# Token rows of the residual taken from the v matmuls and added on VectorE

**Profiler page.** How to read it: one execution, slowest core, us unless ns; L and a number is a source line. 1 busy time by engine, 2 the same in 40 slices (tenths; PEclk the granted TensorE clock), 3 DMA queues, 4 the chain that set the end, 5 groups by cost and what they waited for, 6 DMA issues and landing times.

```text
span 150.2 us, 6400 instructions
## 1 busy us (share of the span) xinstructions
PE 127.5 (85%) x2772; PEld 113.5 (76%) x2772; DVE 108.3 (72%) x338; ACT 83.8 (56%) x198; POOL 42.5 (28%) x63
## 2 busy tenths in 40 slices
PE   6996699999996999998696698997999399899740
PEld 2395599998985989987585687975899299789630
DVE  1395640797799198699994959999785987578641
ACT  3485652699596465897843917784425333606400
POOL 0000092539450500232300000333033303834810
PEclk9999999999998699999999869999999999999995
DMA  4999940000000000000000000000000000202012
GB/s 134 419 416 406 419 189 0 4 4 0 13 4 4 0 4 4 4 4 4 4 4 4 7 0 4 4 7 0 4 0 2 0 4 2 70 0 74 32 43 74
DMA packets 3054, 8.92 MB, mean 59 GB/s; under 512 B 336, under 2 KB 1488, under 8 KB 3024
## 3 DMA queue, kind: packets, MB, share of 16 engines
q1 hardware_dynamic: 2736, 7.70, 13.2%
q10 hardware_dynamic: 288, 0.79, 1.4%
HBM read 7.43 MB, written 1.05 MB: 56 GB/s over the span
## 4 chain that ended last, share of the span: by engine, by line
PE 63%; DVE 20%; issue 8%; ACT 3%; POOL 3%; POOLq 0%; DVEq 0%; ACTq 0%
PE bank L713 56%; POOL split_lo L250 2%; DVE x_f L490 2%; DVE rs_y L482 2%; PE bank L840 2%; PE bank L841 2%; DVE row_max L644 1%; DVE sc L646 1%; DVE rs_t L479 1%; ACT x_f L335 1%; DVE x_f L520 1%; DVE rs_t L476 1%; DVE o_norm L620 1%; PE bank L869 1%; PE bank L894 1%
## 5 line engine op out<-in xcount | busy, mean ns | idle before, releaser
L250 POOL TENSOR_TENSOR split_lo<-x_f,split_hi 128x256 fp32r<-128x256 f32 x36 | 26.1, 748 | 61.8 <-ACT split_hi L303 61.8
L303 ACT ACTIVATE split_hi<-x_f 128x256 fp32r<-128x256 f32 (+2 forms) x29 | 15.9, 556 | 6.8 <-DVE x_f L490 4.0
L335 ACT ACTIVATE x_f<-bank 128x256 f32<-128x256 f32 x24 | 8.9, 384 | 18.3 <-PE bank L713 18.2
L713 PE MATMUL bank<-h1T_hi,gate_hi 128*128 128x256 f32 x48 | 13.0, 293 | 3.3 <-DVE h1T_lo L563 2.6
L490 DVE TENSOR_TENSOR x_f<-x_f,bank 128x256 f32<-128x256 f32 x24 | 9.9, 417 | 6.2 <-ACT x_f L335 5.7
L713 PE MATMUL bank<-tok_w_hi,split_hi 128*128 128x256 f32 x48 | 12.5, 296 | 2.0 <-POOL split_lo L250 1.9
L713 PE MATMUL bank<-v_all,wx 32*32 32x16 f32 x1024 | 10.5, 180 | 3.6 <-ACT wx L303 2.1
L713 PEld LDWEIGHTS bank<-v_all,wx 32*32 32x32 f32 x1024 | 9.5, 104 | 5.0 <-ACT wx L303 2.5
L713 PE MATMUL bank<-wqkv_hi,hT_hi 128*128 128x512 f32 (+1 forms) x32 | 11.5, 358 | 1.5 <-DVE hT_lo L556 1.5
L713 PE MATMUL bank<-h1T_hi,up_hi 128*128 128x256 f32 x48 | 12.5, 282 | 0.0
L713 PE MATMUL bank<-h1T_lo,up_hi 128*128 128x256 f32 x48 | 12.5, 281 | 0.0
(11 more groups left out here) (108 smaller groups left out, 358.4 us busy)
## 6 DMA issues: line engine op xcount, KB each, us to landing
x_f<-in_x SPq DMA_DIRECT2D x3, 768.0 KB, 8.6
out_tokens<-x_f SPq DMA_DIRECT2D x8, 128.0 KB, 1.7
raw<-in_tok_w ACTq DMA_DIRECT2D x2, 384.0 KB, 5.6
x_f<-in_x SPq DMA_DIRECT2D x2, 384.0 KB, 5.4
raw<-in_wqkv SPq DMA_DIRECT2D x1, 768.0 KB, 7.5
raw<-in_w_gate SPq DMA_DIRECT2D x1, 768.0 KB, 7.4
raw<-in_w_up SPq DMA_DIRECT2D x1, 768.0 KB, 8.7
raw<-in_w_down SPq DMA_DIRECT2D x1, 768.0 KB, 6.9
```

The costliest lines, as they stand in the source:

```text
L250: return nc.gpsimd.tensor_tensor(dst, a, b, ALU.subtract)
L303: return nc.scalar.activation(dst, src, ACT.Copy, **kw)
L335: nc.scalar.activation(silu_sb[:, n % 2, :], hidden_ps(n)[:, 0:chunk], ACT.Silu, scale=WEIGHT_SCALE).then_inc(silu_done, 1)
L713: return nc.tensor.matmul(dst, a, b, start=first, stop=last)
```

**Starting point.**

| | before |
|---|---|
| time, median of 3 runs | 151.27 us (150.86 to 152.34) |
| profiled execution: time, span | 152.07 us, 150.2 us |
| TensorE (PE) busy | 127.5 us, 85% |
| VectorE (DVE) busy | 108.3 us, 72% |
| ScalarE (ACT) busy | 83.8 us, 56% |
| GpSimd (POOL) busy | 42.5 us, 28% |
| chain that ended last | PE 63%, DVE 20%, issue 8%, ACT 3%, POOL 3% |

**Computes.**

```python
h = patches @ W.T + b                       # 768 -> 256
q, k, v = h @ Wq, h @ Wk, h @ Wv
w = softmax(s1) - lam * softmax(s2)         # scores of rope(q), rope(k)
attn = rms_norm(w @ v) * g * (1 - LAMBDA_INIT)
h = layernorm(h + attn @ Wo)                # the residual of this case
h = layernorm(h + ffn(h))
```

**Change tried.** The moving operand `wqkv_hi` gets 256 more columns. For k = 0 the last 512 columns are [identity, v columns, zeros], for k = 1 the columns of v come first and then the identity, so that the v matmuls of the hi terms put the tokens as rows on both sides of v in one whole PSUM bank: [h of k = 0, v, h of k = 1]. The first of the six matmuls goes over 512 columns, three over 384, and the two with `wqkv_lo` over 256 as before. ScalarE copies the whole bank (512 columns in place of 256) to `vh_all`, a ring of six groups. The identity matmuls of `output_projection` and ScalarE's copy to `y_sb` are gone; VectorE adds the projection in PSUM and the token rows of `vh_all` into `y_sb`, ahead of its statistics.

```diff
             act.wait_ge(small_in, 16)
-            copy(ident_r[:], ident).then_inc(ident_ready, 1)
+            for k in range(k_model):
+                copy(wqkv_hi[:, k, ident_at[k]:ident_at[k] + P], ident)
+            act.wait_ge(zeros_ready, 1)
+            copy(wqkv_hi[:, 0, 3 * dim + P:4 * dim], lo_abs[:, 0:P]).then_inc(ident_ready, 1)
             act.wait_ge(wqkv_in, 16)
             for k in range(k_model):
-                copy(wqkv_hi[:, k, :], wqkv_f[:, k, :]).then_inc(wqkv_hi_ready, 1)
+                copy(wqkv_hi[:, k, 0:2 * dim], wqkv_f[:, k, 0:2 * dim])
+                copy(wqkv_hi[:, k, v_part[k]], wqkv_f[:, k, 2 * dim:3 * dim]).then_inc(wqkv_hi_ready, 1)
...
-            def projected(g):
-
-                act.wait_ge(y_done, g + 1)
-                at_least(act, h1_ready, g - 1)
-                copy(y_sb[:, g % 2, :], y_ps).then_inc(y_saved, 1)
...
                     act.wait_ge(qkv_done, t + 3)
-                    copy(v_all[:, t + 2, :], v_ps).then_inc(v_saved, 1)
+                    at_least(act, y_saved, t - 3)
+                    copy(vh_all[:, (t + 2) % 6, :, :].rearrange("p a b -> p (a b)"), vh_ps).then_inc(v_saved, 1)
...
+            def residual(g):
+
+                dve.wait_ge(y_done, g + 1)
+                dve.wait_ge(v_saved, g + 1)
+                nc.vector.tensor_tensor(y_sb[:, g % 2, :].rearrange("p (k m) -> p k m", k=k_model),
+                                              y_ps.rearrange("p (k m) -> p k m", k=k_model), vh_all[:, g % 6, 0::3, :], ALU.add).then_inc(y_saved, 1)
...
                 if norm:
+                    residual(t - 4)
                     dve.wait_ge(y_saved, t - 3)
                     stats_made = mark(nc.vector.bn_stats(stats[:, :], y_sb[:, t % 2, :]))
...
+                for k in range(k_model):
+                    place, moving = vh_ps[:, h_and_v[k]], wqkv_hi[:, k, 2 * dim:3 * dim + P]
+                    if k == 0:
+                        matmul(vh_ps, hT_hi[:, k, cols(t)], wqkv_hi[:, k, 2 * dim:4 * dim], True, False)
+                    else:
+                        matmul(place, hT_hi[:, k, cols(t)], moving, False, False)
+                    matmul(place, hT_lo[:, k, cols(t)], moving, False, False)
+                    last = matmul(vh_ps[:, P:P + dim], hT_hi[:, k, cols(t)], wqkv_lo[:, k, 2 * dim:3 * dim], False, k == k_model - 1)
                 last.then_inc(qkv_done, 1)
...
                 for k in range(k_model):
-                    matmul(y_ps, onT_f[:, k, :], wo_g[:, k, :], k == 0, False)
-                for k in range(k_model):
-                    dst = y_ps[:, k * P:(k + 1) * P]
-                    matmul(dst, hT_hi[:, k, cols(t)], ident_r[:, :], False, False)
-                    last = matmul(dst, hT_lo[:, k, cols(t)], ident_r[:, :], False, k == k_model - 1)
+                    last = matmul(y_ps, onT_f[:, k, :], wo_g[:, k, :], k == 0, k == k_model - 1)
                 last.then_inc(y_done, 1)
```

More of the change, by code:

```diff
@@ L61, in vit_layer @@
         neg_lam = sb("neg_lam", [P, 1])
-        ident_r = sb("ident_r", [P, P], F32R)
         ones = sb("ones", [P, 1])
@@ L73, in vit_layer @@
         tok_w_hi, tok_w_lo = (sb(f"tok_w_{h}", [P, k_tok, dim], F32R) for h in ("hi", "lo"))
-        wqkv_hi, wqkv_lo = (sb(f"wqkv_{h}", [P, k_model, 3 * dim], F32R) for h in ("hi", "lo"))
+        wqkv_lo = sb("wqkv_lo", [P, k_model, 3 * dim], F32R)
+        wqkv_hi = sb("wqkv_hi", [P, k_model, 4 * dim], F32R)
+        ident_at = (2 * dim, 3 * dim)
+        v_part = [slice(2 * dim + P, 3 * dim + P), slice(2 * dim, 3 * dim)]
+        h_and_v = [slice(0, 3 * P), slice(P, 4 * P)]
         wo_g = sb("wo_g", [P, k_model, dim])
@@ L92, in vit_layer @@
         h1T_hi, h1T_lo = (sb(f"h1T_{h}", [P, k_model, tokens], F32R) for h in ("hi", "lo"))
-        v_all = sb("v_all", [P, groups, dim])
+        vh_all = sb("vh_all", [P, 6, 4, P])
         h1_all = sb("h1_all", [P, groups, dim])
@@ L132, in vit_layer @@
         qk_ps = bank[1][:, :]
-        v_ps, h1T_ps = bank[2][:, 0:dim], bank[2][:, dim:2 * dim]
+        vh_ps, h1T_ps = bank[2][:, :], bank[2][:, 0:dim]
         qT_ps, kT_ps = bank[3][:, 0:dim], bank[3][:, dim:2 * dim]
@@ L437, in _ @@
                                              bias=tok_b[:, k:k + 1]).then_inc(hT_hi_ready, 1)
-                if exists(t - 3):
-                    projected(t - 3)
                 if t == first_step:
@@ L548, in projection_lo @@
                 dve.wait_ge(wqkv_hi_ready, k + 1)
-                nc.vector.tensor_tensor(wqkv_lo[:, k, :], wqkv_f[:, k, :], wqkv_hi[:, k, :].bitcast(F32),
-                                        ALU.subtract).then_inc(wqkv_lo_ready, 1)
+                nc.vector.tensor_tensor(wqkv_lo[:, k, 0:2 * dim], wqkv_f[:, k, 0:2 * dim], wqkv_hi[:, k, 0:2 * dim].bitcast(F32),
+                                        ALU.subtract)
+                nc.vector.tensor_tensor(wqkv_lo[:, k, 2 * dim:3 * dim], wqkv_f[:, k, 2 * dim:3 * dim],
+                                        wqkv_hi[:, k, v_part[k]].bitcast(F32), ALU.subtract).then_inc(wqkv_lo_ready, 1)
             def tokens_lo(p):
@@ L828, in weighted_values @@
                                           wx[side(c), g, i, :, :].rearrange("p e s -> p (e s)"),
-                                          v_all[side(c), t, col:col + vd], True, True)
+                                          vh_all[side(c), t % 6, :, :].rearrange("p a b -> p (a b)")[:, P + col:P + col + vd], True, True)
                 last.then_inc(o_done, 1)
@@ L851, in projections @@
                     pe.wait_ge(wqkv_lo_ready, 1)
-                for ps, part_of in ((qk_ps, slice(0, 2 * dim)), (v_ps, slice(2 * dim, 3 * dim))):
-                    for k in range(k_model):
[L854 to L860, removed]
+                for k in range(k_model):
+                    if t == 0:
+                        pe.wait_ge(wqkv_hi_ready, k + 1)
+                    matmul(qk_ps, hT_hi[:, k, cols(t)], wqkv_hi[:, k, 0:2 * dim], k == 0, False)
+                    matmul(qk_ps, hT_lo[:, k, cols(t)], wqkv_hi[:, k, 0:2 * dim], False, False)
+                    if t == 0:
+                        pe.wait_ge(wqkv_lo_ready, k + 1)
+                    matmul(qk_ps, hT_hi[:, k, cols(t)], wqkv_lo[:, k, 0:2 * dim], False, k == k_model - 1)
+                if t == 0:
+                    pe.wait_ge(ident_ready, 1)
+                for k in range(k_model):
+                    place, moving = vh_ps[:, h_and_v[k]], wqkv_hi[:, k, 2 * dim:3 * dim + P]
[5 more added lines that the diff above has]
+                    last = matmul(vh_ps[:, P:P + dim], hT_hi[:, k, cols(t)], wqkv_lo[:, k, 2 * dim:3 * dim], False, k == k_model - 1)
                 last.then_inc(qkv_done, 1)
@@ L876, in output_projection @@
                 if t == 0:
-                    pe.wait_ge(hT_lo_ready, 1)
                     pe.wait_ge(wo_scaled, 1)
-                    pe.wait_ge(ident_ready, 1)
                 for k in range(k_model):
-                    matmul(y_ps, onT_f[:, k, :], wo_g[:, k, :], k == 0, False)
-                for k in range(k_model):
-                    dst = y_ps[:, k * P:(k + 1) * P]
-                    matmul(dst, hT_hi[:, k, cols(t)], ident_r[:, :], False, False)
-                    last = matmul(dst, hT_lo[:, k, cols(t)], ident_r[:, :], False, k == k_model - 1)
+                    last = matmul(y_ps, onT_f[:, k, :], wo_g[:, k, :], k == 0, k == k_model - 1)
                 last.then_inc(y_done, 1)
```

**Outcome.** The kernel now needs 0.99% more time.

| | before | changed |
|---|---|---|
| time, median of 42 runs each | 151.86 us (149.57 to 154.94) | 153.52 us (150.85 to 155.95) |
| ratio to before, 95% interval | | 1.0099 (1.0065 to 1.0134) |
| profiled execution: time, span | 152.07 us, 150.2 us | 154.17 us, 152.3 us |
| TensorE busy, VectorE busy, ScalarE busy | 127.5, 108.3, 83.8 us | 126.8, 111.7, 83.4 us |

The kernel became 1.0% slower.

A forecast was written before the change was run, and what follows sets the result against it. TensorE was taken to bound the early and most feed-forward steps, VectorE steps 4, 7 and 8. Identity matmuls -4.0, wider v matmuls +2.1, VectorE's sum +1.3 made -0.6 us: 150.7 us, range 149.0 to 152.6 us.

The forecast's parts named there:

- 4.0 us on the end's path: Output projection: dropping four identity matmuls per group, 0.67 us each group, saves 4.0 us in steps 3, 5, 6, 8, 9, 10.
- The wider v matmuls, "2.1 us": TensorE, 640 more columns per group, about 0.30 us: 1.5 us in steps -2 to 2, 0.6 in steps 3 and 5.
- 1.3 us, in steps 4, 7 and 8: VectorE's 256-column sum out of PSUM, 0.42 us per group, lengthens the chain in those steps; elsewhere it fills waits for TensorE.
- The other side: All eight sums count (3.4 us), v matmuls cost 2.4 us, identity matmuls return 4.0 us: about 153.1 us; over 1% slower 0.20.

**Why the prediction was wrong.**

The forecast was 150.7 us, faster by 0.6 us; the kernel became 1.0% slower (ratio 1.0099, 1.0065 to 1.0134). The main cause: taking the identity matmuls away returns 1.6 ± 0.7 us, while what does their work in their place costs more, 1.6 ± 0.65 us of wider v matmuls on TensorE and about 0.7 to 1.2 us for the sum on VectorE. About 0.6 us more goes with a lower granted clock. Together that is 0.7 to 1.2 - 1.6 + 1.6 + 0.6 = 1.3 to 1.8 us, and 1.0% of 151.86 us is 1.5 us. The parts were measured by kernels that undo or do one of them alone, and are given at equal clock: one line fitted through 108 runs says that the time rises by 0.49 us for each us of (1 - granted clock) x span, and with it all are brought to the same clock (± is 95%).

**The identity matmuls, "4.0 us on the end's path".** This is the step that failed. The 0.67 us per group, from the first identity matmul to the next scores, was right, and 2.0 us of it were booked in steps 3, 5 and 6. Of these about 1.2 us came back: without the matmuls and with nothing else changed, step 3 became 0.36 us shorter and steps 4 to 6 together 0.85 us. But the prediction also booked 2.0 us in steps 8, 9 and 10, because the chain of waits runs over TensorE's matmuls there, 6.05 us in one piece. (For step 8 it contradicts itself: it calls the step bound by VectorE and still books TensorE's saving there.) That chain also runs over VectorE between those pieces (the Newton steps of the reciprocal roots, then `o_norm` or the norm), and TensorE waited 0.8 and 2.6 us for it in the kernel before. Less matmul work ahead of such a wait makes the wait longer: with the identity matmuls dropped and nothing else changed they are 1.7 and 3.0 us, in the changed kernel 1.7 and 3.2 us. With the identity matmuls put back in these three steps alone the waits shrank to 1.1 and 2.8 us, and the kernel took 0.6 ± 0.65 us more at equal clock, not 2.0 us; by the steps of its profile, 0.45 us at most.

**The wider v matmuls, "2.1 us".** Right within the bounds, if high. The starts show 0.29 us per group, and with them narrow again the changed kernel was 1.6 ± 0.65 us faster at equal clock. In the early steps TensorE has no gap to take them in (busy for 8.00 of 8.00 us); even so two of these steps became only 0.4 us longer (14.81 against 14.41 us), and why not 0.58 us is open.

**VectorE's sum, "1.3 us, in steps 4, 7 and 8".** The size is near: 1.2 ± 0.65 us by undoing it in the changed kernel, 0.7 ± 0.5 us by doing it alone in the kernel before, and 0.6 and 0.7 us by the profiles of these two pairs. The places were partly luck. Step 7 keeps all of it (7.47 against 7.01 us from the row maximum, where the softmax begins, to `o_norm`, the attention's output after its norm), step 10 keeps 0.2 us, and the last group's sum, in step 11, nearly all. Step 8 keeps nothing, since VectorE waits for ScalarE's activation there without the sum. In step 4 the same stretch to `o_norm` is 7.53 us with the sum and 7.65 us in the kernel before, where a small VectorE operation took 0.76 us in place of 0.17 us beside GpSimd's work; delayed by the sum it comes after that work.

**The other side, "153.1 us, if every sum counts".** The time was near by luck, the reason was wrong: undoing the sum gave 1.2 ± 0.65 us and not 3.4 us, and the identity matmuls were worth less than the 4.0 us that this case too allowed them.

**What the prediction did not look at: the clock.** The changed kernel ran at a mean granted clock of 0.961, the kernel before at 0.969, so that (1 - granted clock) x span is 5.97 us on the mean against 4.71 us, and (5.97 - 4.71) x 0.49 = 0.6 us by the fitted line. In its profile the clock falls to 0.74 and 0.83 between 105 and 113 us, right after TensorE had waited 1.7 us for `o_norm`; sixteen matmuls took 3.25 us there and 2.14 us before, and the step took 1.5 us more than in the kernel with narrow v matmuls, which has the same work there (10.52 against 8.98 us). With the identity matmuls dropped from the kernel before and nothing added the clock was lowest, 0.954, and of 1.6 us only 0.5 us remained in the measured ratio of 0.997. The Trainium skill says that TensorE's clock has two levels and that the engine's own activity sets which one is granted ("TensorE: Matmul & The Clock Gate", Part 1: The HAM clock gate); the trace agrees, in that this low stretch, and the two late ones with the identity matmuls dropped, each follow one in which TensorE was short of work. The reverse does not hold here: with narrow v matmuls TensorE waited the same 1.7 us, and later was busy for only 0.85 of 4.00 us, and the clock stayed at 1.00 behind both. That the lighter load caused the lower mean clock is therefore likely and not shown.

What stays open: the clock's 0.6 us rests on a fitted line and not on a run that held the clock, and most runs of the changed kernel were not made side by side with those of the experiments. The sum's cost is not settled between 0.7 and 1.2 us, though the profiles speak for the lower end. The rest of the change, ScalarE's wider copy and the split of the weights, was not run alone; at equal clock the whole change cost 1.3 ± 0.4 us, of which the three parts above make 0.7 to 1.2 us.

**What to carry to other kernels.**

A chain that passes from engine to engine returns from a cut only what lies behind the last wait for another engine: for each piece on the chain look at the wait in front of the next one, and see whether it would simply grow. Work moved from a stage with gaps into one without is paid for where it lands and hardly repaid where it leaves: 0.29 us per group into steps where TensorE was mostly busy (8.00 of 8.00 us in the early ones) weighed as much, 1.6 us, as 0.67 us per group out of steps where it often waited. Look at the granted clock beside the time: here the kernels with less TensorE work mostly ran at a lower mean clock (0.954 with the identity matmuls dropped, 0.969 before), which can take part of a gain back.

**What the runs showed of the hardware.**

Two VectorE operations took longer when they met GpSimd's subtractions. One, on 128x16 elements, took 0.76 us in place of 0.17 us in the kernel before. The other, in step 4 of the kernel before with its identity matmuls dropped:

```profile
68.82 2.34 POOL L250 TENSOR_TENSOR tok_w_lo<-raw,tok_w_hi 128x256 fp32r<-128x256 f32 x3 [4.90 <-ACT raw L303]
69.06 0.82 DVE L625 TENSOR_SCALAR h_all<-y_sb,mv,rs_y 128x256 f32<-128x256 f32 x1
```

The same operation takes 0.41 us where GpSimd is idle, and in the kernel before, where it starts 0.15 us ahead of GpSimd's. With the identity matmuls dropped the next row maximum comes 1.08 us after `o_norm` in place of 0.66 us, and that is the 0.42 us by which step 4 became longer there: a shift of a fraction of a microsecond decides whether the two meet. The Trainium skill says that GpSimd shares its SBUF interfaces with VectorE and that VectorE instructions contend with it when they have two SBUF inputs or run in a 2-port mode ("GPSIMD Engine Reference", 8. Key points); the trace agrees that the two engines contend, and shows a single 256-column operation at twice its time. Whether this operation ran in such a mode, no run here shows.
